# Batch moments of a hidden layer from transposed tiles of its input, in an attention and mixture-of-experts kernel

**Profile.** One profiled execution on the slowest core, in us unless ns is written; L12 is line 12 of the kernel. 1 busy time (PEld: TensorE's weight loads), 2 busy tenths in 40 slices (PEclk: granted clock), 3 DMA queues, 4 the chain that ended last, 5 costly groups with the idle time before them and its releaser, 6 DMA issues. The chain is left out here.

```text
span 2645.4 us, 54386 instructions
## 1 busy us (share of the span) xinstructions
PE 2387.8 (90%) x16356; PEld 2055.5 (78%) x16356; DVE 1800.3 (68%) x3932; ACT 1242.4 (47%) x1842; POOL 1359.0 (51%) x1227
## 2 busy tenths in 40 slices
PE   3778899899969999999999999999994999999945
PEld 0224329777749999999999999999994999999944
DVE  4898568566656766676766677677653888888843
ACT  3663587677713333333333333333332666666623
POOL 1774366477723455445545544554442566766620
PEclk9898899999979999999999999999996999999966
DMA  9443767222270000000000000000001555555458
GB/s 193 118 129 95 156 141 274 79 72 78 71 259 12 16 13 18 18 12 16 18 14 14 18 18 13 14 15 15 8 12 55 168 169 166 163 168 172 131 203 304
DMA packets 94421, 239.99 MB, mean 91 GB/s; under 512 B 21977, under 2 KB 36829, under 8 KB 93664
## 3 DMA queue, kind: packets, MB, share of 16 engines
q1 hardware_dynamic: 66272, 173.43, 22.4%
q10 hardware_dynamic: 10752, 33.04, 3.9%
q0 software_dynamic: 17280, 32.32, 3.4%
HBM read 143.25 MB, written 95.42 MB: 90 GB/s over the span
## 5 line engine op out<-in xcount | busy, mean ns | idle before, releaser
L922 ACT ACTIVATE pt<-ps 128x512 f32<-128x512 f32 x512 | 299.6, 596 | 483.4 <-PE ps L1001 469.0
L1242 PE MATMUL ps<-va,pt 128*128 128x129 f32 x4096 | 498.0, 274 | 0.0
L2086 POOL DMA_INDIRECT slots_x<-xg,sslot x248 | 245.9, 991 | 484.6 <-DVE sslot L1828 362.9
L1242 PEld LDWEIGHTS ps<-va,pt 128*128 128x128 f32 x4096 | 480.7, 191 | 3.5
L2112 POOL DMA_INDIRECT y_tok<-ye,ids x284 | 283.6, 999 | 188.8 <-DVE ye L1907 89.8
L1764 DVE TENSOR_REDUCE nmax<-ps 128x1 f32<-128x1024 f32 x256 | 305.3, 1213 | 12.1 <-PE ps L1253 11.8
L999 PE MATMUL ps<-qt,xt 128*128 128x256 f32 x1024 | 296.0, 289 | 1.5 <-DVE qt L1836 1.4
L1001 PE MATMUL ps<-qt,xt 128*128 128x256 f32 x1024 | 288.7, 282 | 0.0
L1000 PE MATMUL ps<-qt,xt 128*128 128x256 f32 x1024 | 288.6, 282 | 0.0
L973 ACT ACTIVATE hm<-ps,wr 128x512 f32<-128x512 f32 x284 | 193.5, 688 | 167.9 <-PE ps L1001 167.5
L1353 PE MATMUL ps<-w_sb,hm 128*128 128x128 f32 x2272 | 265.1, 275 | 0.0
(11 more groups left out here) (355 smaller groups left out, 5346.8 us busy)
## 6 DMA issues: line engine op xcount, KB each, us to landing
wr<-in_w_rows SPq DMA_DIRECT2D x71, 578.0 KB
slots_x<-blank SPq DMA_DIRECT2D x108, 216.0 KB, 2.0
xe<-slots_x SPq DMA_DIRECT2D x71, 288.0 KB
xin<-in_x SPq DMA_DIRECT2D x32, 512.0 KB, 3.3
y_tok<-zeros SPq DMA_DIRECT2D x64, 256.0 KB, 2.0
hm<-y_tok SPq DMA_DIRECT2D x32, 512.0 KB, 4.8
out<-ot ACTq DMA_DIRECT2D x32, 512.0 KB, 4.4
xc<-in_x SPq DMA_DIRECT2D x32, 256.0 KB, 12.6
```

The costliest lines, as they stand in the source:

```text
L922: nc.scalar.activation(pt[:, qq % 2, 2 * kp:2 * kp + 2, :], ps[:, 4 + kp % 2, :].rearrange("p (k n) -> p k n", k=2), ACT.Exp).then_inc(exp ...
L1242: ins = mm(ps[:, 6 + q % 2, 0:C + 1], pt[:, q // 2 % 2, k, q % 2 * P:(q % 2 + 1) * P], va[:, k, :], start=(k == 0), stop=(k == TILES - 1))
L2086: g.indirect_dma_start(slots_x, bass.IndirectOffsetOnAxis(sslot[:, k:k + 1], 0), rows_of(b)[:, k, :], None, bounds_check=SLOTS - 1, oob_is ...
```

**Old kernel.**

| | us |
|---|---|
| median of 3 runs | 2649.25 |
| lowest, highest | 2647.47, 2649.32 |
| the profiled execution's own time | 2647.24 |
| its span in the profile | 2645.4 |

**Reference program.**

```python
def bn(x):
    m = x.mean(axis=(0, 2, 3), keepdims=True)
    v = ((x - m) ** 2).mean(axis=(0, 2, 3), keepdims=True)
    return (x - m) * lax.rsqrt(v + EPS)
x1, x2, x3, x4 = jnp.split(x, 4, axis=1)
xa1 = x1 * jax.nn.sigmoid(conv(jax.nn.relu(bn(conv(x1, pa_w1))), pa_w2))      # 1x1: 32 -> 128 -> 32
xa2 = jax.nn.relu(bn(conv(x2, la_w, padding=(1, 1))))                          # 3x3
xm = blurpool(maxpool3(x3))
gate = jax.nn.sigmoid(bn(xh1 + xw1 + xh2 + xw2))                               # four convolutions of xm
xa3 = x3 * gate[:, :, ri][:, :, :, ci]
x4p, idx1 = maxpool2x2(x4)
xa4 = maxunpool2x2(bn(ga12(x4p, ...)), idx1)                                   # ga12 begins with maxpool2x2 and a 1x1
x_att = jnp.concatenate([xa1, xa2, xa3, xa4], axis=1)
x = x + conv(jax.nn.relu(bn(conv(x_att, mlp_w1))), mlp_w2)
# then, on tokens of 128 channels: self-attention over 1024 tokens of an image, and 8 experts (top 1)
```

**Patch.**

1. The moments of the hidden layer come from the input alone. With S the 32 x 32 matrix of mean products of input channels and m the mean of the input, the mean of hidden channel j is w_j . m and its mean square is w_j' S w_j. Four images (one of each group of eight) lie stacked in 128 partitions. Tiles of 128 x 128 of them are transposed on PE, copied by ACT to SBUF beside a column of ones, and multiplied with themselves into one PSUM bank (64 transposes, 64 matmuls of 129 columns). DVE cuts out the four diagonal blocks, and three small matmuls with the weights give both moments.
2. High and low parts, the 96-row matmuls and the statistics of the hidden layer in the first stage are gone, from all engines.
3. The weights of the 3x3 convolution and the constants are the first loads, and PE waits for these two alone. The fourth quarter is loaded through one buffer and pooled in groups 0 to 3 of the loop. The first quarter is loaded twice: in stacked chunks for the moments, and into its place for the second stage, in groups 4 to 7.
4. The loop over the images is written out. The first small matmul of the fourth quarter, its relu, and the scale of the hidden layer move into groups 5 to 7.
5. In the second stage images 0 and 1 of the second quarter are normalised on DVE, not on ACT, and the dummy matmuls ahead of the gates' convolutions (WARM) go from 6 to 2.

```diff
-WARM = 6
+WARM = 2
+QUADS = 16
+X1_GROUPS = range(1, 5)
-BY_DVE = range(ROOTS_AT - 1, ROOTS_AT + 4)
+BY_DVE = (0, 1, *range(ROOTS_AT - 1, ROOTS_AT + 4))
-    d["pa1"] = pa_w1.reshape(P, DS).T
+    d["pa1"] = np.tile(pa_w1.reshape(P, DS).T, (4, 1))
...
@@ sync
-            for n in range(4):
-                if n >= 2:
-                    sp.wait_ge(xc_free, n - 1)
-                load_chunk(96, n, n)
-                if n == 1:
-                    for tile, name in weights:
-                        sp.dma_start(tile[:, :], d[name]).then_inc(w_ld, 16)
-                    load_x1(0)
-            for g in range(1, G):
-                load_x1(g)
...
+            for tile, name in first_weights:
+                sp.dma_start(tile[:, :], d[name]).then_inc(first_ld, 16)
             load_x3(0)
-            with sp.Fori(0, BG - 1) as i:
-                sp.wait_ge(x3_free, i + 1)
-                load_x3(i + 1)
+            load_chunk(96, 0, 0)
+            load_chunk(0, 1, 0)
+            for tile, name in weights:
+                sp.dma_start(tile[:, :], d[name]).then_inc(w_ld, 16)
+            for n in range(1, BG):
+                if n <= 3:
+                    sp.wait_ge(xc_free, n)
+                    load_chunk(96, 0, n)
+                sp.wait_ge(x3_free, n)
+                load_x3(n)
+                if 2 <= n <= 4:
+                    sp.wait_ge(x1t_full, 4 * (n - 1))
+                    load_chunk(0, 1, n - 1)
+                if n >= 4:
+                    load_x1(n - 4)
@@ scalar
-            def four_images(n):
-                for k in range(4):
-                    high_parts(n * 4 + k + 2, k % 2)
-                    la_image(n * 4 + k, k)
...
+            def tile_copies1(q):
+
+                act.wait_ge(x1t_full, q + 1)
+                wait_at_least(act, gx1_free, q - 1)
+                copy(gx1[:, q % 2, :, 0:C], bank(q % 2).rearrange("p (t c) -> p t c", c=C)).then_inc(gx1_ready, 1)
+
+            for n in range(BG):
+                for k in range(4):
+                    la_image(n * 4 + k, k, n * 4 + k + 2 < B)
+                    if n in X1_GROUPS:
+                        tile_copies1((n - X1_GROUPS[0]) * 4 + k)
...
@@ tensor
-            pe.wait_ge(w_ld, W_ALL)
-            pe.wait_ge(pa1_ready, 3)
-
-            def hidden1(b, p, k, bk):
-
-                pe.wait_ge(xs_lo[k], b + 1)
-                pe.wait_ge(xs_hi2, b + 1)
-                mm(bk, pa1s[:, :], xs[:, 2 * p + k, :], start=True, stop=True).then_inc(pa_full, 1)
+            pe.wait_ge(first_ld, 16 * len(first_weights))
...
+            def tiles1(q):
+
+                pe.wait_ge(xc_ld[1], 64 * (q // 4 + 1))
+                for t in range(4):
+                    at = (q % 4 * 4 + t) * P
+                    ins = nc.tensor.transpose(bank(q % 2)[:, t * P:(t + 1) * P], xc[:, 1, at:at + P], ident)
+                ins.then_inc(x1t_full, 1)
+
+            def products1(q):
+
+                pe.wait_ge(gx1_ready, q + 1)
+                for t in range(4):
+                    ins = mm(ps[:, 2, 0:C + 1], gx1[:, q % 2, t, 0:C], gx1[:, q % 2, t, :], start=q == 0 and t == 0, stop=q == QUADS - 1 and t == 3)
+                ins.then_inc(gx1_free, 1)
+
+            pe.wait_ge(gram1_ready, 1)
+            for n in range(BG):
                 for k in range(4):
-                    b = i * 4 + k
-                    for half in range(2):
-                        pe.wait_ge(pa_free, b * 2 + half + 1)
-                        hidden1(b, k % 2, half, bank(2 * (k % 2) + half))
+                    b = n * 4 + k
                     pe.wait_ge(la_evac, b + 1)
                     pe.wait_ge(la_stat, b + 1)
-                    la_image(k, i * 2 + k // 2)
+                    la_image(k, b // 2)
+                    q = (n - X1_GROUPS[0]) * 4 + k
+                    if 1 <= q <= QUADS:
+                        products1(q - 1)
+                    if 0 <= q < QUADS:
+                        tiles1(q)
+                if n == 5:
+                    pe.wait_ge(w_ld, W_ALL)
+                    pe.wait_ge(xp_ready, 1)
+                    mm(bank(0), gm[:, 0:P], a2[:, :], start=True, stop=True).then_inc(p1_full, 1)
+                    pe.wait_ge(gram1_ready, 2)
+                    mm(ps[:, 3, 0:P], gram1[:, 0:C], pa1[:, :], start=True, stop=True)
+                    mm(ps[:, 3, 256:257], pa1[:, :], gram1[:, C:C + 1], start=True, stop=True).then_inc(m1_full, 1)
+                if n == 6:
+                    pe.wait_ge(gram1_ready, 3)
+                    mm(ps[:, 3, 257:258], prod1[:, :], gx1[:, 0, 0, C:C + 1], start=True, stop=True).then_inc(m1_full, 1)
...
             pe.wait_ge(h_ready, 1)
+            for g in range(G):
+                pe.wait_ge(x1_ld[g], 16)
             hidden_image(0)
+
+            pe.wait_ge(own_moments, OF_LA)
+            mm(ps[0:64, 4, 0:2], mean4[0:64, 0:64], st[0:64, 0, 0:2], start=True, stop=True).then_inc(all_moments, 1)
@@ vector
-            def four_images(n, s, last=False):
+            for n in range(BG):
                 for k in range(4):
                     b = n * 4 + k
-                    for half in range(2):
-                        dve.wait_ge(pa_full, b * 2 + half + 5)
-                        link.alone()
-                        v.bn_stats(bn_pa[:, bass.ds((b * 2 + half) * 6, 6)], bank(2 * (k % 2) + half)).then_inc(pa_free, 1)
-                    if not (last and k >= 2):
-                        low_half(b + 2, k % 2)
                     dve.wait_ge(la_evac, b + 5)
...
+                    if k == 0 and n < 4:
+                        pooled4(n)
+                    elif k == 1:
                         dve.wait_ge(x3_ld, n * 64 + 64)
                         pairs3(xv, xv, H, rows)
...
@@ gpsimd
-                for k in range(4):
-                    low_half(n * 4 + k, k % 2)
-                    if last and k < 2 or before and k >= 2:
-                        pool.wait_ge(xs_lo[0], n * 4 + k + 1)
-                        blur(n - 2 + k // 2, s, (k + 2) % 4)
...
```

More of the change, by code:

```diff
@@ L222, in build @@
         v4_scope.close()
-        pa1 = cs("pa1_sb", [DS, P])
+        pa1 = cs("pa1_sb", [P, P])
         la = cs("la_sb", [P, 3 * 64])
@@ L228, in build @@
         sqb = cs("sqb_sb", [P, 1])
-        xs_scope = ExitStack()
-        xs = sb("xs", [3 * DS, 4, N512], F32R, xs_scope)
-        xs_scope.close()
         xc = cs("xc", [P, 2, 2 * HW])
@@ L255, in build @@
         mlp2_scope.close()
-        mr = cs("mr", [P, BG * XM * XM])
+        mr_wide = cs("mr", [P, 8 * (C + 1)])
+        mr = mr_wide[:, 0:BG * XM * XM]
+        gx1 = mr_wide[:, :].rearrange("p (s t c) -> p s t c", s=2, t=4)
         xap_scope = ExitStack()
@@ L287, in build @@
         prod = scratch[:, 256:256 + MLP]
-        bn_pa = cs("bn_pa", [P, CHUNKS * 6])
+        prod1 = cs("prod1", [P, P])
         bn_la = cs("bn_la", [64, B * 6])
-        pa1s = cs("pa1s", [3 * DS, P], F32R)
+        gram1 = cs("gram1", [P, C + 1])
         pr = x2
@@ L316, in build @@
         x2_zero = sem("x2_zero")
-        pa_full, pa_free = sem("pa_full"), sem("pa_free")
+        pa_full = sem("pa_full")
         la_full, la_evac, la_stat = sem("la_full"), sem("la_evac"), sem("la_stat")
@@ L339, in build @@
         pb_relu, pg_full, pg_sig, xa1_ready = (sem(n) for n in ("pb_relu", "pg_full", "pg_sig", "xa1_ready"))
-        pa1_ready, xs_hi, xs_hi2 = sem("pa1_ready"), sem("xs_hi"), sem("xs_hi2")
-        xs_lo = [sem(f"xs_lo{k}") for k in range(2)]
+        first_ld = sem("first_ld")
+        x1t_full, gx1_ready, gx1_free, gram1_ready, m1_full = (sem(n) for n in (
+            "x1t_full", "gx1_ready", "gx1_free", "gram1_ready", "m1_full"))
         act_chain = sem("act_chain")
@@ L453, in build @@
         out_st = [sem(f"out_st{k}") for k in range(2)]
-        weights = [(consts, "consts"), (pa1, "pa1"), (pa2, "pa2"), (la, "la"),
+        first_weights = [(la, "la"), (consts, "consts")]
+        weights = [(pa1, "pa1"), (pa2, "pa2"),
                    (gm, "g_mats"), (gcol, "g_cols"), (sqm, "sq"), (sqb, "sq_b")]
@@ L566, in _, with load_chunk @@
         def _(sp):
-            def load_chunk(ch0, n, q):
+            def load_chunk(ch0, k, q):
                 for g in range(G):
-                    sp.dma_start(xc[DS * g:DS * (g + 1), n % 2, :].rearrange("c (b n) -> c b n", b=2),
-                                 x[images(g, q), ch0:ch0 + DS, :].rearrange("b c n -> c b n")).then_inc(xc_ld[n % 2], 16)
+                    sp.dma_start(xc[DS * g:DS * (g + 1), k, :].rearrange("c (b n) -> c b n", b=2),
+                                 x[images(g, q), ch0:ch0 + DS, :].rearrange("b c n -> c b n")).then_inc(xc_ld[k], 16)
             def store_masks(n):
@@ L580, in load_x1 @@
                              x[BG * g:BG * (g + 1), 0:DS, :].rearrange("b c n -> c b n")).then_inc(x1_ld[g], 16)
-            for n in range(4):
-                if n >= 2:
-                    sp.wait_ge(xc_free, n - 1)
-                load_chunk(96, n, n)
```

(130 more changed lines are left out.)

**Predicted.** The prediction took the first stage to be bound by loads until about 42 us, then by DVE, leaving PE or loads to set the pace. It summed 34 + 10 - 2 as 42 to 50 us saved: 2603 us, range 2580 to 2625.

**After the run.** About level: a run takes 0.33% more time than it did.

| | before | changed |
|---|---|---|
| median, us | 2648.28 (12 runs) | 2658.15 (12 runs) |
| lowest, highest | 2645.78, 2650.48 | 2648.82, 2664.99 |
| ratio, with 95% interval | | 1.0033 (1.002 to 1.0046) |
| profiled execution, its span | 2647.24, 2645.4 | 2659.8, 2657.8 |

The kernel became about 10 us slower; 45 us less had been forecast. The first fence shows stretches of 20 us of the changed kernel, with the columns of the earlier trace rows.

The account below looks back on a forecast made before the run.

Parts of the forecast that it names:

- what bounds the stage before: First stage: PE idle until about 42 us with DMA full at 211 GB/s, then DVE busy 17.6 of 20 us.
- when PE begins: Start of the first stage: PE can begin near 12 us, behind only two small loads and the first image.
- what PE has to do: First stage: convolutions about 3.6 us an image, sixteen quads of transposes and products 2.3 us each; 115 + 37 = 152 us.
- the convolutions end near 172 us: First stage: its last convolution ends near 172 us, 34 earlier than the 206.3 us before.
- the term for waits: First stage: PE partly waits out the 5 us load of each of three single-buffered stacked chunks, 5 to 10 us in all.
- strongest counter-case: First stage: chunks and 4 MB more loads starve image loads, lower clock stretches PE; turns at 235 us, about 2655; slower 0.02.
- what lies between the last convolution and the turns: Between the stages: pooling, blur and transposes remain, about 16 us instead of 26, ten less.
- the second stage keeps its length: Second stage: length unchanged, except that two more normalisations on DVE may cost it 2 us.
- four dummy matmuls are 3.7 us of gain: Ahead of the second stage's turns: four of six dummy matmuls gone, 3.7 of 5.5 us, within the ten us less.
- The two normalisations moved to DVE: Second stage: two more normalisations on DVE may cost 2 us.
- 34 + 10 - 2: Whole kernel: 34 us from earlier convolutions, 10 before the turns, minus 2 in the second stage, given as 42 to 50 us.

**Why the prediction was wrong.**

**The outcome.** The change made the kernel slower by 0.33% (2658.15 against 2648.28 us), where 45 us less had been forecast. It has two causes. The first stage gained nothing, because its pace passed from DVE to the loads: PE, TensorE, now waits 47.5 us for images and 22.8 us for chunks of the input. And leaving out four of the six dummy matmuls ahead of the second stage's turns costs about 9 us: done alone on the kernel before it gave 2658.45 us, a ratio of 1.0029 (1.0014 to 1.0043, or 4 to 11 us), and with the six put back the changed kernel took 2648.6 us, 0.9991 (0.998 to 1.0002), as before.

**Right: what bounds the stage before, and when PE begins.** DVE's 71.5 us of statistics and rests are gone, from 120 to 140 us its busy time fell from 17.6 to 6.3 us, and PE's waits for DVE inside the loop fell from 27.6 us to 3.9. PE was to begin near 12 us, and did at 9.1.

**Right in its sum: what PE has to do.** PE's work was forecast at 152 us, 115 for the convolutions and 37 for the transposes and products. Added up by line, as the forecast was, the trace has 43.3 + 40.5 + 38.3 us of convolution and 11.3 + 19.0 us of transposes and products, 152.4 us. The agreement is partly luck: the first term is 7 us above its forecast, the second 7 us below, and the lines overlap. PE's own busy time up to the last convolution is 138 us.

**Wrong: that the convolutions end near 172 us.** They ended at 213.6. The step that failed is the term for waits: 5 to 10 us for the chunks and none for the images. Measured were 22.8 us for the chunks and 47.5 us for the images of the convolution; PE was idle for 67 us between its start and the last convolution. Each image's load is issued only when the convolution two before it has ended, and its 0.5 MB must come while PE does one other image. Before, that was 5.1 us at DVE's pace, and the wait was 4.2 us in all. The change took DVE's pace away and moved the pooling chunks, new chunks of the first quarter and its bulk loads into the same loop: over the first 200 us the core now moved 33.5 MB against 29.2 (the sums of GB/s times 20 us). Where 1.5 MB stood in the other queue, an image was used 9.8 us after its issue began. The prediction named this starvation as its strongest counter-case, with the turns beginning at 235 us, and left it out of the sum; they began at 230.4.

Four runs show that the loads pace the stage. With the loads of 30 of the 32 images left out, the last convolution started at 143.0 instead of 213.0 us and the kernel took 2595.4 us. With three of the four stacked chunks of the first quarter not loaded and all of PE's work kept, it started at 184.4: the chunk waits were gone, while the image waits stayed, at 54.2 us. With the bulk loads of the first quarter moved behind the convolutions, it started at 188.8. With three quarters of the transposes and products left out and all loads kept, only at 195.7, and the image waits rose to 77.3 us: most of the time in which PE has no work it waits. Issuing the images from ACT and the rest from SP didn't help against this. The Trainium skill, in "DMA: Bandwidth & Descriptors", section "Queues, rings and completion order", says that SP and ACT own one ring each on the same 16 engines, and that an engine takes turns between them packet by packet; the 9.8 us of the image beside 1.5 MB of other loads agree with shared engines, and in what order the packets went no run here shows.

Waits are paid for twice, as the granted clock falls behind them. Behind a wait of 6.1 us the first part of the convolution took 1.94 us, and five us later 1.02; the granted clock was 0.72 of full speed from 160 to 180 us, a mix of 1.2 and 2.4 GHz. Over the whole stage PE needed 138 us for its work at a mean clock of 0.82, and 119 us for the same work at 0.92 where the loads of 30 images were left out. The Trainium skill, in "TensorE: Matmul & The Clock Gate", section "HAM oscillation — how this bites in real kernels", tells of a kernel that waits for a load in each step and begins each step at the low clock. The 1.94 us behind the wait and the 1.02 us later agree with it.

**Right: what lies between the last convolution and the turns.** It was 26 us, and 16 were forecast; it is 16.8 (213.6 to 230.4).

**Wrong: that the second stage keeps its length, and that four dummy matmuls are 3.7 us of gain.** They stand in PE's way for 3.7 us, but in turn 5 of the second stage PE needs the result of a chain of 48 multiply-adds on DVE, the depthwise convolutions of the fourth quarter, and that doesn't come earlier when PE does. It comes later. Each turn has one multiplication on POOL of 2.3 to 2.8 us, and in every profile the chain's instruction on DVE that ran beside one took 2.2 to 2.8 us, where their medians are 0.6 and 0.4 us. With six dummies the turns begin 2.7 and 3.5 us behind the chain, four of these multiplications fall into it, and it takes 33.3 and 33.4 us; with two they begin 0.5 and 0.7 us behind it, a fifth falls in, and it takes 35.3 and 35.4. (The first of each pair is the changed kernel, the second the kernel before.) Where the bulk loads were moved, three fell in and it took 31.4 us. That the fifth multiplication is what lengthens the chain is read from these profiles, and no run tests it alone.

The changed kernel met the end of the chain with a wait of 4.2 us, then ran matmuls at half clock (3.77 us for four that otherwise take 1.98), and its turns lasted 166.9 us against 159.3. The profiles divide by the number of dummies: with six the turns lasted 159.3 and 157.2 us, with two 166.8, 166.9, 168.8, 170.8, 172.4 and 182.8 us, in six kernels whose first stages differ by up to 70 us. The last of these also waits 10.8 us for a load that was moved there. The two normalisations moved to DVE, for which the prediction had set 2 us, don't show: the kernel with six dummies still has them.

The prediction's last sum is also off by itself: 34 + 10 - 2 is 42 us, no term gives the 50, and its 2603 us are 46 below the time before.

**What stays open.** Where the 9 us are lost is read for the changed kernel alone: its turns begin at the same time with two dummies and with six, and a matmul that starts at 301.4 us with six starts at 310.9 with two, so the loss lies at the wait in turn 5 and the low clock behind it. In the kernel before with two dummies alone the wait in turn 5 was 3.4 us, but the turns had begun 3.9 us earlier and by 300 us the two kernels were level. Its profile lost the 9 us behind a wait of 9.7 us that ends at 318 us, where the low clock held for 37.5 us. That long stretch doesn't follow from two dummies by itself: behind a wait of 9.7 us at the same matmul the low clock held for 13.7 us in the changed kernel and in two more with two dummies, as with six. The whole runs show that leaving out the dummies costs about 9 us; they scatter too, as three of 17 executions of the kernel before took 2660 to 2662 us and three of 12 of the changed kernel 2649 to 2651, and why is not known. The last 7 us between the two profiled spans lie behind the turns; with two dummies alone the difference at the end of the turns, 9.3 us, was 9.6 at the end of the span, so that run has no such drift, and where the 7 us come from was not looked into.

**What to carry to other kernels.**

When a change takes the pacing engine's work away, price the next limit by the loads: for each buffer that is refilled only after use, ask whether issue to landing fits into the time of the other buffers at the new pace, with every other load of that stretch in flight. Bulk loads that were issued ahead of a loop were paid for once; moved into it they delay the small loads that each step waits for. And don't book idle filler work on TensorE as a gain: test its removal alone, as the engine may only arrive earlier at a wait and then work at half clock, and what it sets off earlier on another engine may lengthen what it waits for.

**What the runs showed of the hardware.**

A low clock had no fixed length: after waits of 8.2 to 9.7 us at the same matmul, full speed came back after about 14 us in five profiles, after 20.5 us in one and after 37.5 us in two. One image load of 0.5 MB took 9.8 us from the start of its issue to its use beside 1.5 MB of other loads, against a median of 3.0 to 3.4 us from issue to landing for its parts over the whole stage. A multiply-add on DVE that ran beside a multiplication on POOL (32 x 1024 in float32, 2.3 to 2.8 us) took 2.2 to 2.8 us, where the medians are 0.6 and 0.4 us. Four dummy matmuls of 384 columns, 3.7 us of work, were worth about 9 us.
